# Sorting each token's four experts and gathering their rows by planes instead of by batches

## What was changed

Each token's four experts are sorted by number (`max` on the numbers, largest first), so that choice 3 is the smallest number. A place in `ys` is now choice, partition, tile: four planes of 2 MB. SyncE waits for the groups of the first 3/4 of all slots, then, for planes 3, 2 and 1 in turn, for those late groups that can hold a row of the plane (experts up to 28, 29 and 30), and loads each plane whole; plane 0 is loaded in four parts after all scatters. TensorE adds planes in that order into eight banks of 512 columns, now for all batches, with its waits ahead of the sums unchanged. VectorE multiplies two batches at a time, and VectorE and GpSimd share the additions to `X`; the stores are eight instead of 16.

```diff
-            pool.iota(place_no[:, :], [[P * TPB * TOPK, NB], [1, TPB * TOPK]], base=0, channel_multiplier=TPB * TOPK,
+            pool.iota(place_no[:, :], [[TPB, NB], [1, TPB], [NT * P, TOPK]], base=0, channel_multiplier=NT,
...
# VectorE, routing of each batch
-                step(dve.tensor_copy(ids.rearrange("p (t k) -> p t k", t=TPB), topi[:, :, 0:TOPK]))
+                step(dve.tensor_copy(ids[:, :, 0:TOPK], topi[:, :, 0:TOPK]))
+                step.wait()
+                for t in range(TPB):
+                    last = dve.max(top_ids[:, t, :], ids[:, t, :])
+                step(last)
...
# SyncE
+            groups = SLOTS // YGROUP
+            for g in range(groups // 2):
+                sp.wait_ge(s[f"yst{g}"], 16 * YGROUP * LIVES)
+            for n, k in enumerate((3, 2, 1)):
+                for g in range(8):
+                    life = sp.value_load(awaited[0:1, n * 8 + g:n * 8 + g + 1], min_val=1, max_val=LIVES)
+                    sp.wait_ge(s[f"yst{groups // 2 + g}"], life * (16 * YGROUP))
+                    settle(sp)
+                if k == 3:
+                    sp.dma_start(modb[:, :, 0:2, :].rearrange("p b m d -> p b (m d)"),
+                                 ysv[3].rearrange("p (b w) -> p b w", b=NB)).then_inc(s["k_rows3"], 16)
+                elif k == 2:
+                    sp.dma_start(w13[:, 0:NB * PW], ysv[2]).then_inc(s["k_rows2"], 16)
...
+            for g in range(groups // 2, groups):
+                sp.wait_ge(s[f"yst{g}"], 16 * YGROUP * LIVES)
+            for i in range(4):
+                part_of = slice(i * NB * PW // 4, (i + 1) * NB * PW // 4)
+                sp.dma_start(YQ[:, part_of], ysv[0][:, part_of]).then_inc(s[f"late_rows{i}"], 16)
...
# TensorE
             pe.wait_ge(s["xg_ev"], XSTEPS)
             pe.wait_ge(s["y_ev"], XG * (XSTEPS + 2))
...
+            for k in (3, 2, 1):
+                pe.wait_ge(s[f"k_rows{k}"], 32 if k == 1 else 16)
+                for q in range(NPAIR):
+                    pe.matmul(bank(q), ident[:, :], choice_rows(k, q), start=(k == 3), stop=False, skip_group_check=True)
+            for q in range(NPAIR):
+                if q % 2 == 0:
+                    pe.wait_ge(s[f"late_rows{q // 2}"], 16)
+                pe.matmul(bank(q), ident[:, :], choice_rows(0, q), start=False, stop=True, skip_group_check=True
+                          ).then_inc(s["ks_pe"], 1)
...
# VectorE, the end
+            for q in range(NPAIR):
+                dve.wait_ge(s["ks_pe"], q + 1)
+                dve.tensor_tensor(gated[q].rearrange("p (b t d) -> p b t d", b=2, t=TPB),
+                                  bank(q).rearrange("p (b t d) -> p b t d", b=2, t=TPB),
+                                  modb[:, 2 * q:2 * q + 2, 3, :].unsqueeze(2).to_broadcast([P, 2, TPB, D]), ALU.mult
+                                  ).then_inc(s["gate_s"], 1)
+                if q > 0:
+                    add_gated(q - 1)
```

More of the change, by code:

```diff
@@ L229, in build, with choice_rows, added_on_pool @@
         tag = [sb(f"tag{i}", [P, XG, 2]) for i in range(4)]
[L230 to L236, removed]
+        ids = sb("ids", [P, TPB, 8])
+        top_ids = sb("top_ids", [P, TPB, 8])
+        late_first = sb("late_first", [1, 8])
+        past = sb("past", [1, TOPK - 1, 8])
+        awaited = sb("awaited", [1, (TOPK - 1) * 8], I32)
+        w2_flat = w2r[:, :, :].rearrange("p e d -> p (e d)")
+        PW = TPB * D
+        free_w2 = (NE - TOPK) // TPB
+        def choice_rows(k, q):
+            at_ = 2 * q * PW
+            if k == 3:
+                return modb[:, 2 * q:2 * q + 2, 0:2, :].rearrange("p b m d -> p b (m d)")
+            if k == 2:
+                return w13[:, at_:at_ + 2 * PW]
+            if k == 1:
+                return w2_flat[:, at_:at_ + 2 * PW] if 2 * q < free_w2 else w13[:, NB * PW:(NB + 2) * PW]
+            return YQ[:, at_:at_ + 2 * PW]
+        gated = [YQ[:, (NB + 2 * q) * PW:(NB + 2 * q + 2) * PW] for q in range(NPAIR)]
+        def added_on_pool(q):
+            return q % 2 == 0
         PS = ctx.enter_context(nc.psum_tensor("PS", [P, 8, 512], F32))
@@ L250, in build @@
              cnt_pe zero_ready zero_done  x_rows0 x_rows1 x_rows2 x_rows3  tv_pe tv_ready t_ready tw_pe tw_ready
-            xt_pe xt_ev gu_pe sg_act a_dve at_pe at_act y_pe y_ev xg_ev yz yst0 yst1 yst2 yst3 pad_ready pad_done settled
-             acc_s sum_s acc_ready ost0 ost1 ost2 ost3 ks_pe scat0 scat1 scat2 scat3 h2_copies""".split()
-        names += [f"g_rows{i}" for i in range(len(G))] + [f"g_free{i}" for i in range(len(G))]
+            xt_pe xt_ev gu_pe sg_act a_dve at_pe at_act y_pe y_ev xg_ev yz pad_ready past_ready pad_done settled
+             gate_s sum_dve sum_pool late_rows0 late_rows1 late_rows2 late_rows3 k_rows1 k_rows2 k_rows3 ost0 ost1 ost2 ost3 ks_pe scat0 scat1 scat2 scat3 h2_copies""".split()
+        names += [f"yst{i}" for i in range(SLOTS // YGROUP)]
         s = {n: sem(n) for n in names}
@@ L449, in _ @@
                     load_pair(rows, 2 * pair)
[L451 to L459, removed]
+            ysv = ys[0:YROWS, :].rearrange("(k p n) d -> k p (n d)", k=TOPK, p=P)
+            sp.wait_ge(s["past_ready"], 1)
+            groups = SLOTS // YGROUP
[6 more added lines that the diff above has]
+                    settle(sp)
+                if k == 3:
+                    sp.dma_start(modb[:, :, 0:2, :].rearrange("p b m d -> p b (m d)"),
+                                 ysv[3].rearrange("p (b w) -> p b w", b=NB)).then_inc(s["k_rows3"], 16)
+                elif k == 2:
+                    sp.dma_start(w13[:, 0:NB * PW], ysv[2]).then_inc(s["k_rows2"], 16)
+                else:
+                    sp.dma_start(w2_flat[:, 0:free_w2 * PW], ysv[1][:, 0:free_w2 * PW]).then_inc(s["k_rows1"], 16)
+                    sp.dma_start(w13[:, NB * PW:(NB + 2) * PW], ysv[1][:, free_w2 * PW:]).then_inc(s["k_rows1"], 16)
+            for g in range(groups // 2, groups):
[3 more added lines that the diff above has]
+                sp.dma_start(YQ[:, part_of], ysv[0][:, part_of]).then_inc(s[f"late_rows{i}"], 16)
         @block.gpsimd
@@ L482, in _ @@
             pool.iota(tile_no[:, :], [[P, 2]], base=0, channel_multiplier=1, allow_small_or_imprecise_dtypes=True)
-            pool.iota(place_no[:, :], [[P * TPB * TOPK, NB], [1, TPB * TOPK]], base=0, channel_multiplier=TPB * TOPK,
+            pool.iota(place_no[:, :], [[TPB, NB], [1, TPB], [NT * P, TOPK]], base=0, channel_multiplier=NT,
                       allow_small_or_imprecise_dtypes=True)
+            pool.iota(late_first[:, :], [[YGROUP * P, 8]], base=(LIVES * SLOTS - 8 * YGROUP) * P, channel_multiplier=0,
+                      allow_small_or_imprecise_dtypes=True)
+            pool.memset(ids[:, :, :], -1.0)
             for j, first in enumerate((YGROUP - 1, YGROUP + 2 * XG)):
@@ L676, in y_rows @@
                                 out=ys, out_offset=bass.IndirectOffsetOnAxis(ap=yidx[:, n:n + 1], axis=0),
-                                in_=YQ[:, n * D:(n + 1) * D], in_offset=None).then_inc(s[f"yst{n // 16}"], 16)
+                                in_=YQ[:, n * D:(n + 1) * D], in_offset=None).then_inc(s[f"yst{n // YGROUP}"], 16)
             pool.wait_ge(s["tw_ready"], 1)
@@ L682, in _ @@
                 y_rows(life)
+            for q in range(NPAIR):
+                if added_on_pool(q):
+                    pool.wait_ge(s["gate_s"], q + 1)
+                    settle(pool)
+                    rows = X[:, 2 * TPB * q:2 * TPB * (q + 1), :].rearrange("p n d -> p (n d)")
+                    pool.tensor_tensor(rows, rows, gated[q], ALU.add).then_inc(s["sum_pool"], 1)
         @block.scalar
@@ L881, in clear @@
                             act.wait_ge(s[f"scat{j}"], 16 * NT * TOPK // GROUP)
-                    if n >= SLOTS // XG and m % 16 == 0:
-                        act.wait_ge(s[f"yst{m // 16}"], 16 * 16)
+                    if n >= SLOTS // XG:
+                        act.wait_ge(s[f"yst{m // YGROUP}"], 16 * YGROUP)
                     act.activation(YQ[:, m * D:(m + XG) * D], zero[:, :].to_broadcast([P, XG * D]), ACT.Copy)
@@ L906, in _ @@
             outv = out.rearrange("b (t p) d -> p (b t) d", p=P)
-            for b in range(NB):
-                act.wait_ge(s["acc_ready"], b + 1)
-                act.dma_start(outv[:, b * TPB:(b + 1) * TPB, :], tok(X, b, 0, TPB)).then_inc(s[f"ost{b % 4}"], 16)
+            for q in range(NPAIR):
+                act.wait_ge(s["sum_pool" if added_on_pool(q) else "sum_dve"], q // 2 + 1)
+                act.dma_start(outv[:, 2 * TPB * q:2 * TPB * (q + 1), :], X[:, 2 * TPB * q:2 * TPB * (q + 1), :]
+                              ).then_inc(s[f"ost{q % 4}"], 16)
             for i in range(4):
-                act.wait_ge(s[f"ost{i}"], 16 * NB // 4)
+                act.wait_ge(s[f"ost{i}"], 16 * NPAIR // 4)
         @block.tensor
@@ L1518, in _ @@
             dve.wait_ge(s["yr_ready"], 1)
-            STEPS_M, STEPS_R, STEPS_G = 4, 11, 15
```

(32 more changed lines are left out.)

## The program it belongs to

```python
x = x + ga * attn_and_mlp(layernorm(x) * (1 + ca) + sa)
h = layernorm(x) * (1 + cb) + sb                     # 4096 tokens x 128
scores = sigmoid(h @ gate_w.T)                       # 32 experts
_, topk_ids = top_k(scores + e_bias, 4)
topk_w = scores at topk_ids, divided by their sum
out = sum over the 4 chosen e of topk_w * ((silu(h @ w1[e]) * (h @ w3[e])) @ w2[e])   # inner width 96
x = x + gb * out
```

## Baseline

| what | value |
|---|---|
| median of three runs | 798.15 us |
| the profiled execution: time, span | 805.0 us, 803.1 us |
| busy: TensorE, VectorE, ScalarE, GpSimd | 65%, 54%, 41%, 48% |
| mean granted TensorE clock | 0.797 |
| indirect scatters to `ys` | 128, 122.9 us busy, first at 524.5 us, last at 768.8 us |
| loads of `ys` | 16 of 512 KB |

### Profiler output for the unedited kernel

How to read it: one execution, slowest core, us unless ns; L and a number is a source line. 1 busy time by engine, 2 the same in 40 slices (tenths; PEclk the granted TensorE clock), 3 DMA queues, 4 the chain that set the end, 5 groups by cost and what they waited for, 6 DMA issues and landing times.

```text
span 803.1 us, 15740 instructions
## 1 busy us (share of the span) xinstructions
PE 518.2 (65%) x4460; PEld 408.8 (51%) x4461; DVE 432.5 (54%) x1404; ACT 329.3 (41%) x732; POOL 388.7 (48%) x620
## 2 busy tenths in 40 slices
PE   2579999999887767656663220585486665767337
PEld 0346666666655655545552210574386655666326
DVE  5869888888874734546554650142243333343317
ACT  1268888888884342344233300342343333332100
POOL 5556666666520523656565653055444535545510
PEclk8579999999999977577856555697788778987659
DMA  8990000002305000111111123433222313322158
GB/s 237 313 239 5 0 0 1 0 0 90 123 2 157 35 27 30 45 45 45 44 45 45 49 74 96 111 93 90 67 71 76 93 55 91 87 76 69 40 224 312
DMA packets 68852, 66.29 MB, mean 83 GB/s; under 512 B 8912, under 2 KB 60336, under 8 KB 68800
## 3 DMA queue, kind: packets, MB, share of 16 engines
q1 hardware_dynamic: 52096, 43.64, 18.7%
q0 software_dynamic: 8192, 17.84, 6.3%
q10 hardware_dynamic: 8512, 4.20, 1.8%
HBM read 40.86 MB, written 27.93 MB: 86 GB/s over the span
## 4 chain that ended last, share of the span: by engine, by line
PE 38%; issue 18%; another core or an unknown queue 14%; DVE 13%; ACT 9%; SPq 3%; DMA 2%; POOL 2%; DVEq 1%; POOLq 0%; ACTq 0%
PE PS L1203 8%; DVE L L1351 5%; PE PS L1084 5%; PE PS L978 4%; PE PS L1096 3%; PE PS L1001 2%; SPq L423 2%; PE PS L953 2%; PE PS L1195 2%; PE PS L1272 2%; PE PS L1221 2%; ACT hid L793 1%; PE PS L1017 1%; PE PS L981 1%
## 5 line engine op out<-in xcount | busy, mean ns | idle before, releaser
L675 POOL DMA_INDIRECT ys<-YQ,yidx x128 | 122.9, 960 | 157.0 <-DVE yidx L1731 123.2
L657 POOL DMA_INDIRECT xs<-YQ,posi x128 | 124.2, 970 | 129.2 <-issue 66.2
L1203 PE MATMUL PS<-BIAS,V 128*128 x320 | 80.5, 408 | 78.5 <-ACT hid L868 38.3
L1351 DVE TENSOR_TENSOR L<-PS,BIAS 128x768 f32<-128x768 f32 x128 | 116.6, 952 | 25.3 <-PE PS L981 23.1
L1729 DVE SCALAR_TENSOR_TENSOR YQ<-PS,tag,YQ 128x128 f32 x160 | 56.1, 351 | 131.2 <-remote 65.0
L723 ACT ACTIVATE PR<-L 128x768 f32<-128x768 f32 x128 | 105.9, 842 | 44.0 <-DVE L L1351 36.7
L1203 PEld LDWEIGHTS PS<-BIAS,V 128*128 128x128 f32 x320 | 67.0, 239 | 84.7 <-issue 84.6
L860 ACT ACTIVATE L<-PS 128x384 f32<-128x384 f32 x40 | 19.7, 491 | 113.1 <-remote 52.3
L1096 PE MATMUL PS<-w2s,hid 128*128 128x128 f32 x256 | 44.0, 342 | 23.3 <-DVE XH L1529 12.0
L978 PE MATMUL PS<-YQ 32*128 32x256 f32 x512 | 47.3, 439 | 16.7 <-DVE L L1351 15.4
L1096 PEld LDWEIGHTS PS<-w2s,hid 128*128 128x128 f32 x256 | 40.7, 250 | 30.8 <-ACT hid L793 24.7
(11 more groups left out here) (275 smaller groups left out, 1141.5 us busy)
## 6 DMA issues: line engine op xcount, KB each, us to landing
PR<-xs SPq DMA_DIRECT2D x160, 72.0 KB
BIAS<-ys SPq DMA_DIRECT2D x12, 512.0 KB, 7.4
modb<-mod_rows SPq DMA_DIRECT2D x1, 4096.0 KB, 14.1
dist_rep<-dist_row SPq DMA_DIRECT2D x4, 768.0 KB, 7.9
xs<-pad_row SPq DMA_DIRECT2D x33, 72.0 KB, 13.7
xs<-pad_row SPq DMA_DIRECT2D x1, 2304.0 KB, 17.5
X<-in_x ACTq DMA_DIRECT2D x4, 512.0 KB, 6.3
BIAS<-dist_rep SPq DMA_DIRECT2D x4, 512.0 KB, 7.8
```

The source lines that it names most:

```text
L657: pool.indirect_dma_start(out=xs, out_offset=bass.IndirectOffsetOnAxis(ap=posi[j][:, t * TOPK + k:t * TOPK + k + 1], axis=0), in_=ROWS[j][ ...
L675: pool.indirect_dma_start(out=ys, out_offset=bass.IndirectOffsetOnAxis(ap=yidx[:, n:n + 1], axis=0), in_=YQ[:, n * D:(n + 1) * D], in_offs ...
L1203: last = pe.matmul(bank(2 + 2 * par + j // 2, 2 * INNER, (j % 2) * 2 * INNER), xgT[par][:, j * P:(j + 1) * P], w13[:, bass.ds(e * (2 * INN ...
L1351: return dve.tensor_tensor(L[u % 2][:, :].rearrange("p (j w) -> p j w", j=2), PS[:, at:at + 2, 0:HW], BIAS[:, u, :].rearrange("p (j w) -> ...
```

## Measured

The kernel now needs 2.5% more time.

The kernel became slower: 823.72 us median (814.5 to 828.2, 10 runs) against 800.09 us (796.54 to 805.03, 10 runs), a ratio of 1.025, 95% interval 1.0205 to 1.0296, or about 20 us. The profiled execution took 822.59 us, with a span of 820.9 us.

What follows compares the result with a forecast made beforehand. TensorE was to be the bound: from 764.8 us, 28.3 of sums plus 3 slow start, ending near 796; VectorE and a store give about 800.5 against 803.1. With a possibly earlier last addition and 1 us routing: forecast 796, between 787 and 804.

Steps and rivals of the forecast that it cites:

- The change takes three quarters of the loads out of the last stretch: Last stage: three quarters of the loads that keep the DMA engines 86% busy at 318 GB/s leave this stretch.
- if the last expert has fewer than 512 rows: Last stage, loads: in this case plane 1 also waits for the last group and plane 0 lands some 7 us later.
- TensorE becomes the bound, with 28.3 us of sums and 3 us for a slow start: Last stage: TensorE's 64 matmuls start only after the last addition at 764.8 us and end near 796.
- The slow start: First sums on TensorE: 3 us added, as the first 24 records took 8.93 us where 5.3 would do.
- some 2.5 us saved: End of the kernel: about 800.5 us against 803.1, before any gain from an earlier last addition.
- The end after the last sum: 4.5 us: After TensorE ends near 796: VectorE's last product and addition, twice 0.43 us, and a store, to about 800.5.
- the 2.7 us that the prediction gave a store: End of the kernel: the store after VectorE's last addition takes 2.7 us.
- The strongest way to slower: plane 3 waits for the second-last group, sums from 771, about 807 us: Last stage: plane 3's load also delays the scatters, so sums start near 771; slower in all had chance 0.15.
- 6.6 us had been worked out from the mean rate: Plane loads, last stage: a plane of 2.1 MB at 318 GB/s takes 6.6 us.
- The routing pays 1 us: Routing: two more small maxima per batch make 5 us of VectorE over 16 batches; 1 us reaches the end.

## Review

### Why the prediction was wrong

The main cause of the slowdown is that the overlap did not take place on these inputs: the rows that were to be loaded while GpSimd still scattered were all loaded after the last scatter. They lie in four planes of 2 MB, one for each of a token's four choices. The changed kernel lets planes 3, 2 and 1 wait for every group of slots that could hold a row of experts up to number 28, 29 and 30. Here the last five experts have 250 of 16384 rows between them, so 16230 rows lie before expert 29, beyond row 15872 where the last group begins, and all three planes waited for the last scatter. Plane 3 was asked for at 773.33 us, 0.1 us after that scatter had landed. With the expert numbers rotated, so that the last three have 849, 716 and 627 rows, plane 3 was asked for 21.3 us before the last scatter was issued, and the same kernel took 1.0046 of the kernel before instead of 1.025; the rotation alone left the kernel before at 1.000.

**The change takes three quarters of the loads out of the last stretch.** This is the step that failed. The prediction's sum let at most plane 1 wait for the last group, "if the last expert has fewer than 512 rows", and did not work out how many rows the last experts have on these inputs: 80, 23 and 51. In fact all loads came after the last scatter, and the first sum came 11.8 us after that scatter's issue instead of 6.2 before the change.

**TensorE becomes the bound, with 28.3 us of sums and 3 us for a slow start.** Right in size: the sums took 30.1 us, against 23.7 before. The first 16 records, two for each matmul of 512 columns, took 9.52 us and later ones 7.03; the granted clock stood at 0.50, the lower of its two levels (1.2 GHz), while TensorE was idle before the sums, averaged 0.74 over their first 9.5 us and was 1.00 (2.4 GHz) over the rest. What was wrong was where this row begins. It was put at the last addition into a slot; it began 15.7 us after it (767.1 to 782.8). With rotated numbers, and SyncE's look-ups replaced by fixed waits for the same groups, it began 0.1 us after that addition, ran 30.2 us without a gap, and the kernel came to 0.9982 (0.9938 to 1.0026) of the kernel before. The forecast of some 2.5 us saved described that case: from the issue of the last scatter to the end it took 31.3 us, against 33.5 of the kernel before with rotated numbers. The slow start is no price of the longer idleness: there TensorE had been idle for 3.6 us only, and the first 16 records took 9.55 us.

**The end after the last sum: 4.5 us.** Short by 3.5. It was 8.0 us in each of the six kernels with the new ending that were profiled, the changed one among them. Up to the end of the last addition there is no difference (2.3 us after the last sum, 2.2 before the change), though that addition, on VectorE beside one on GpSimd, took 1.03 us instead of 0.68. From there to the end 5.7 us passed, against 2.3. The stores have about 1 us of it: all eight of 256 KB are now issued within 6.5 us, where 16 of 128 KB were issued over 21.6 us, and the bytes of the last one had moved 2.5 instead of 1.5 us after the last addition; the 2.7 us that the prediction gave a store, without a row for them, were about right (2.4 to 2.8 measured). The other 2.4 us come after that: 3.2 us with no engine and no DMA busy, against 0.8 before. What fills them stays open.

**The strongest way to slower: plane 3 waits for the second-last group, sums from 771, about 807 us.** The right kind, priced too low: the wait was for the last group, and plane 3 in one transfer took 9.33 us to land, where 6.6 us had been worked out from the mean rate, so that the sums started at 782.8. With plane 3 in four transfers the first sum came 6.4 instead of 11.8 us after the last scatter's issue, but only 1.3 us reached the end, as plane 2 then came late.

**The routing pays 1 us.** Not shown either way. The row counts were ready at 473.2 us instead of 472.2, but they came at 470.1 to 474.2 us in the six profiles with the new routing, and at 472.2 and 473.1 in the two with the old one.

Put together, from the issue of the last scatter to the end: 5.6 us for the later first sum, 6.5 for the longer row of sums and 3.5 for the ending, 15.5 of the about 20 us with rounding. SyncE's look-ups of which groups to wait for are not among them: with all 24 taken out the kernel stayed at 1.025. Leaving out one plane's sums took 4.2 us from that stretch, so the sums were on the path. With full overlap (rotated numbers and fixed waits), against the kernel before with the same numbers, the first sum comes 13 us earlier from the same point, the row of sums is 7.3 us longer and the ending 3.6, so that only some 2 us are won. The remaining 4 to 5 of the about 20 us would lie ahead of the last scatter, where the two profiled executions show 2.3 (768.75 and 771.01). They stay open, as the time of the last scatter moved by 12 us between profiles of kernels that hardly differ up to there.

### What to carry to other kernels

An overlap that is released by data must be counted on the data: work out which wait ends last for the inputs that are run, not for balanced ones. Moving work to an engine pays only if its row still fits behind the point where the engine may start; here TensorE's sums still waited for the last addition, and with the new ending even the full overlap won nothing that could be measured in the kernel's time. No run let TensorE start earlier. If a chain hangs on the first of several loads, the size of that load is the delay. Look-ups that are free behind a busy engine can come onto the path once that engine is earlier.

### What the runs showed of the hardware

- When VectorE and GpSimd added side by side, the one that began second took longer. GpSimd's addition of 512 columns took 1.26 us when it started while VectorE was reading PSUM, and 1.55 us when it started during one of VectorE's additions; VectorE's took 0.68 us, and 1.03 us when it began in the middle of one of GpSimd's. The Trainium skill, page "SBUF — State Buffer", section "SBUF: two separate sides", says that the two engines share a pair of ports under an exclusive lock, which a VectorE operation with two inputs from SBUF needs against a GpSimd operation that reads SBUF, and that the one that comes second blocks. The trace agrees in direction: the VectorE addition that began at 814.17 us ended 0.5 us after GpSimd's (814.66), less than its usual 0.68 us, and GpSimd's that began at 809.53 us ended 1.14 us after VectorE's (809.94), less than the 1.26; spans on GpSimd are rough.
- Eight look-ups on SyncE, each the load of a register with a wait and a semaphore step, set the planes of the changed kernel 6.6 and 5.9 us apart, 0.7 to 0.8 us for one; the load of the register is 0.27 us of it.
